# A recommender tower on one core: twelve tables found by matmul instead of ten, fewer gathers, and a new order of the work

## The chip, the cores and the metric

The kernel runs on one core of a Trainium2 chip. The metric is the device time of one execution in microseconds; the kernel before is given by the median of three runs. The core has TensorE (matmuls; PE in the profile, its weight loads PEld), VectorE (DVE), ScalarE (ACT), GpSimd (POOL) and SyncE (SP), which here only issues DMAs. Each engine works through its own instructions in the order of the program and waits on semaphores.

## The reference, cut to what matters

For each of 512 samples, 27 rows of 128 numbers are looked up, one in each of 27 tables (most of 1000, 1250 or 12500 rows). All pairs of these rows are multiplied (351 dot products), 16 dense numbers are appended, and three dense layers follow. All is fp32.

```python
e = jnp.stack([tbl_0[ids[:, 0]], ..., tbl_26[ids[:, 26]]], axis=1)      # 512 x 27 x 128
dot_products = jnp.einsum('bnd,bmd->bnm', e, e)
z = dot_products[:, c, r]                                               # r, c: below the diagonal, 351
h = jnp.concatenate([z, dense_ctx], axis=1)                             # 512 x 367
h = jnp.maximum(h @ W_top1 + b_top1, 0.0)                               # 367 -> 512
h = jnp.maximum(h @ W_top2 + b_top2, 0.0)                               # 512 -> 256
y = h @ W_top3                                                          # 256 -> 1
```

## The kernel before

The 512 samples are four tiles of 128 (`TILES`). The looked-up rows are needed as columns, with the 128 numbers of a row down the partitions (`rowsT`). They come there in two ways.

*Gathered.* GpSimd issues an indirect DMA for one table and one tile (L323): 128 rows into `rows`, which has buffers for two tiles. TensorE transposes four of them into one bank of PSUM (a "turn", L397), and ScalarE copies the bank into `rowsT` (L590).

*Found.* A table of 1000 rows is loaded whole into SBUF by SyncE (`raw`, 125 partitions of 8 rows, called chunks; three buffers). ScalarE rounds it to fp32r (`high`, L545, the "split"), VectorE takes the rest (`low`, L508). TensorE spreads the ids of the samples over the partitions (`spread_ids`, L345 and L349), and VectorE compares them with the row numbers: `marks`, 1 where partition and chunk hold the sample's row (L503; a unit is two chunks of 512 samples). In the first four jobs ScalarE makes the last unit, as Relu(1 − |id − row|), L559 and L566. A "find" then multiplies `high` and `low` with the marks, two matmuls for each chunk (L384), and ScalarE copies the result into `rowsT` (L582). A table is found for the samples from a given one on, and gathered for the tiles before.

```python
FOUND = [(1, 0), (2, 0), (8, 0), (12, 0), (15, 0), (17, 128), (18, 128), (22, 128), (23, 128), (25, 256)]
```

So five tables are found for all samples, four from sample 128 on, one from 256 on; gathered are 22, 18, 17 and 17 tables in the four tiles, 74 gathers.

For each tile follow the products ("gram", L414): one matmul of 27 columns for each sample, `rowsT` with itself, into four strips of 32 partitions, 128 matmuls in two halves. Each fp32 matmul is two instructions in the trace, each with a weight load: 256 matmul records a tile. VectorE transposes the result (L523); VectorE and ScalarE pick the pairs out of it (L529, L596, L599), TensorE turns them in three blocks ("pairs", L429), VectorE copies them to `zT` (L534). Then come layer 1 (12 matmuls, L446), layer 2 (8, L462) and layer 3 (2, L474), with ScalarE's activations between them (L606, L612, L617).

`steps()` lists the work of TensorE in order; VectorE and ScalarE walk the same list, each doing its part of a step. Results of finds and turns take turns in the two banks of `turn_ps` (ahead of the first product also in the two of `gram_ps`); the pairs and layers share the two banks of `chain`. WARM matmuls of the identity (L355) stand at the start and in two other places.

Of the kernel before, what the change touches and what calls it, by code (L numbers as in the profile page):

```python
# [36 lines left out]
P = 128  # L37
# [6 lines left out]
ROWS, ROWS_EACH = 1000, 8  # L44
TP = ROWS // ROWS_EACH
# [3 lines left out]
FOUND = [(1, 0), (2, 0), (8, 0), (12, 0), (15, 0), (17, 128), (18, 128), (22, 128), (23, 128), (25, 256)]  # L49
JOBS = [(s0, B - s0) for _, s0 in FOUND]  # L50
# [6 lines left out]
def chunks(n):  # L57
    return 1 << (MARK_SIZE // n).bit_length() - 1

UNITS = [(j, c, c + chunks(n)) for j, (_, n) in enumerate(JOBS) for c in range(0, ROWS_EACH, chunks(n))]

HELPED = 4
BY_ACT = [u for u in UNITS if u[0] < HELPED and u[2] == ROWS_EACH]
# [4 lines left out]

def units_of(j):
    return [u for u in UNITS if u[0] == j]
# [8 lines left out]
PLACES = [f for f in range(F) if f not in [x for x, _ in FOUND]] + [f for f, _ in FOUND[::-1]]  # L81
# [11 lines left out]
PER_BANK = BANK // P  # L93
GROUPS = [[range(g, min(g + PER_BANK, ng)) for g in range(0, ng, PER_BANK)] for ng in N_GATHERED]
TURN_BANKS = 2
# [7 lines left out]
PART_BLOCKS = [[0], list(range(1, BLOCKS))]  # L103
EARLY = P // K_STEPS + 1


WARM_ROWS = 6
WARM = 5
WARM_FIRST = 4
WARM_SECOND = 5  # L110


def steps():

    turns = [[("turn", i, g) for g in range(len(GROUPS[i]))] for i in range(len(TILES))]

    order = []
    first = NEEDED[0]
    for j in range(first):
        order += [("find", j), turns[0].pop(0)]
    order += turns[0][:-1] + turns[0][-1:]
    for i in range(len(TILES)):


        t = turns[i + 1] if i + 1 < len(TILES) else []
        lo, hi = NEEDED[i], NEEDED[min(i + 1, len(TILES) - 1)]  # L130
        cut = [lo + (hi - lo) * x // 3 for x in range(4)]
        f = [[("find", j) for j in range(cut[x], cut[x + 1])] for x in range(3)]
        l2 = [("l2", i - 1)] if 0 < i < len(TILES) - 1 else []
        l3 = [("l3", i - 1)] if i else []
        if i + 1 < len(TILES):
            order += [("gram", i, 0)] + t[:1] + [("gram", i, 1)] + l2 + f[0] + t[1:2] + l3
        else:
            order += [("gram", i, 0)] + l3 + [("gram", i, 1)]
        if i + 1 == len(TILES):
            order += [("warm", WARM)]  # L140
        order += [("pairs", i, 0)] + t[2:3] + [("pairs", i, 1)] + f[1]
        if i + 2 < len(TILES):
            order += t[3:4] + f[2] + t[4:] + [("l1", i)]
        else:

            order += [("l1", i)] + t[3:4] + [("l2", i)] + t[4:]
    order += [("l3", i)]
    return order
# [4 lines left out]
RING = [s for s in STEPS if s[0] in ("find", "turn")]  # L153
FIRST_RING = len([s for s in STEPS[:STEPS.index(("gram", 0, 0))] if s in RING])
LAST_FIRST_TURN = ("turn", 0, len(GROUPS[0]) - 1)
TURNS = [s for s in STEPS if s[0] == "turn"]


def marks_order():


    made, used, before = 0, 0, []
    for s in STEPS:
        n = min(len(UNITS), used + MARK_BUFS)
        before.append(UNITS[made:n])
        made = max(made, n)
        if s[0] == "find":
            used += len(units_of(s[1]))
    return before


def build(nc, ids, found_ids, tables, w1, w2, small, denseT, out):
    ctx = ExitStack()
    with ctx:
# [11 lines left out]
        rowsT = sb("rowsT", [P, B * F])  # L186
        rowsT_f = rowsT[:, :].rearrange("p (b f) -> p f b", f=F)

        raw = sb("raw", [TP, RAW_BUFS, ROWS_EACH * D])
        high = sb("high", [TP, SPLIT_BUFS, ROWS_EACH * D], F32R)  # L190
# [466 lines left out]
```

## Time and profile before

| | |
|---|---|
| median of the runs (three, 170.16 to 174.1) | 171.86 us |
| the profiled execution | 172.07 us |
| its span, first to last instruction | 170.3 us |
| mean granted clock of TensorE | 0.82 of full |
| TensorE busy | 106.3 us, 1500 matmul records |
| VectorE / ScalarE busy | 56.6 us / 62.1 us |
| GpSimd busy | 76.6 us, of it 75.8 us in 74 gathers |
| moved by DMA | 11.57 MB |

Busy time is the time in which an engine executes; TensorE's matmuls overlap, and their ends are modelled. An engine's idle time ahead of an instruction is put down to what ended it: another engine's instruction and line, or "issue" where the engine waited for nothing that the profile shows.

### The profile page before, as it was taken

Reading aid. Unit: us, or ns where it says so; the run is one execution under the profiler, and the core shown is the slowest. Engines: PE = TensorE matmul, PEld = TensorE weight load, DVE = VectorE, ACT = ScalarE, POOL = GpSimd, SP = SyncE. Lnnn points to the kernel's source line nnn. Section 1 sums busy time; section 2 is a strip of 40 time slices with the busy share of each in tenths; the row PEclk is TensorE's granted clock in tenths of the full one; section 3 lists DMA queues with packets and bytes.
Section 4 is the critical chain, followed back from the end, with each engine's and each line's share of the span. In section 5 each row is a group of like instructions: output and inputs, shape, how many; then the busy total and the mean of one; then the engine's idle time right before and its main releaser. Section 6 shows DMA issues by size and latency. Waiting matters only on the chain.

```text
span 170.3 us, 3361 instructions
## 1 busy us (share of the span) xinstructions
PE 106.3 (62%) x1500; PEld 86.1 (51%) x1500; DVE 56.6 (33%) x68; ACT 62.1 (36%) x90; POOL 76.6 (45%) x81
## 2 busy tenths in 40 slices
PE   6899999973220110000265968965786955897585
PEld 5676777762110000000244856965666945696583
DVE  5599999992000000000001396920031003100310
ACT  3297999770000000000020294405346521563132
POOL 4777787777777777774053067762000000000000
PEclk9999999998555555555555799996999998799999
DMA  3995655359731121211001011220000000000000
GB/s 99 277 220 158 166 161 152 83 154 275 215 95 50 46 62 46 61 47 46 0 15 50 0 29 48 52 55 24 4 4 0 0 8 0 4 0 4 4 4 0
DMA packets 5195, 11.57 MB, mean 68 GB/s; under 512 B 1840, under 2 KB 2352, under 8 KB 5180
## 3 DMA queue, kind: packets, MB, share of 16 engines
q1 hardware_dynamic: 2812, 6.49, 13.3%
q0 software_dynamic: 2368, 4.85, 11.2%
q8 instruction: 12, 0.20, 0.5%
q14 instruction: 3, 0.02, 0.1%
HBM read 11.34 MB, written 0.00 MB: 67 GB/s over the span
## 4 chain that ended last, share of the span: by engine, by line
PE 54%; issue 32%; ACT 8%; another core or an unknown queue 3%; DVE 2%; POOL 0%; DVEq 0%; POOLq 0%
PE turn_ps L384 16%; PE gram_ps L414 11%; PE chain L446 7%; PE gram_ps L384 5%; ACT rowsT L590 4%; PE chain L462 4%; PE turn_ps L397 4%; PE turn_ps L355 3%; PE ids_ps L349 2%; ACT high L545 1%; DVE gram L523 1%; PE chain L345 1%; ACT rowsT L582 1%; PE chain L429 1%
## 5 line engine op out<-in xcount | busy, mean ns | idle before, releaser
L323 POOL DMA_INDIRECT rows<-tbl,ids_sb x74 | 75.8, 1024 | 39.7 <-issue 21.3
L414 PE MATMUL gram_ps<-rowsT 128*27 128x27 f32 x1024 | 19.9, 200 | 49.6 <-issue 47.5
L414 PEld LDWEIGHTS gram_ps<-rowsT 128*27 128x27 f32 x1024 | 15.0, 111 | 55.0 <-issue 52.4
L590 ACT COPY rowsT<-turn_ps 128x512 f32<-128x512 f32 (+2 forms) x18 | 19.1, 1086 | 54.7 <-PE turn_ps L397 54.6
L503 DVE TENSOR_TENSOR marks<-ids_ps,row_no 125x1024 fp32r<-125x1024 f32 (+1 forms) x34 | 35.5, 1090 | 5.7 <-PE ids_ps L349 5.5
L523 DVE STREAM_TRANSPOSE gram<-gram_ps 128x864 f32<-128x864 f32 x4 | 4.3, 1082 | 89.8 <-PE gram_ps L414 89.8
L384 PE MATMUL turn_ps<-marks,high 125*128 125x384 f32 (+2 forms) x64 | 25.9, 410 | 2.8 <-ACT rowsT L590 1.7
L384 PE MATMUL turn_ps<-marks,low 125*128 125x384 f32 (+2 forms) x64 | 24.3, 385 | 0.0
L384 PEld LDWEIGHTS turn_ps<-marks,high 125*128 125x128 f32 x64 | 13.5, 211 | 6.2 <-issue 2.8
L446 PE MATMUL chain<-zT,w_sb 128*128 128x128 f32 (+1 forms) x96 | 13.6, 298 | 4.0 <-ACT h1T L606 3.3
L446 PEld LDWEIGHTS chain<-zT,w_sb 128*128 128x128 f32 (+1 forms) x96 | 12.6, 208 | 4.6 <-ACT h1T L606 3.5
L384 PEld LDWEIGHTS turn_ps<-marks,low 125*128 125x128 f32 x64 | 13.6, 213 | 1.0
L582 ACT COPY rowsT<-turn_ps 128x384 f32<-128x384 f32 (+2 forms) x8 | 8.1, 1016 | 16.0 <-PE turn_ps L384 11.0
L545 ACT CAST high<-raw 125x1024 fp32r<-125x1024 f32 x10 | 10.9, 1086 | 5.4 <-DMA raw<-tbl 5.4
L508 DVE TENSOR_TENSOR low<-raw,high 125x1024 fp32r<-125x1024 f32 x10 | 12.2, 1217 | 1.2 <-ACT high L545 1.2
L397 PE MATMUL turn_ps<-ident,rows 128*128 128x128 f32 x64 | 11.3, 295 | 2.0 <-issue 1.6
L397 PEld LDWEIGHTS turn_ps<-ident,rows 128*128 128x128 f32 x64 | 8.2, 151 | 3.1 <-issue 1.7
L462 PE MATMUL chain<-h1T,w_sb 128*128 128x128 f32 x64 | 8.8, 294 | 0.0
L606 ACT ACTIVATE h1T<-chain,small_sb 128x128 f32<-128x128 f32 x16 | 5.8, 367 | 7.4 <-PE chain L446 7.4
L462 PEld LDWEIGHTS chain<-h1T,w_sb 128*128 128x128 f32 x64 | 8.1, 204 | 0.1
L596 ACT COPY gram<-gram 128x182 f32<-128x182 f32 x4 | 1.4, 344 | 17.2 <-DVE gram L523 17.2
L355 PE MATMUL turn_ps<-ident 128*128 128x128 f32 x28 | 6.0, 384 | 1.5 <-POOL ident L312 1.5
(38 smaller groups left out, 78.6 us busy)
## 6 DMA issues: line engine op xcount, KB each, us to landing
raw<-tbl SPq DMA_DIRECT2D x10, 448.0 KB
rows<-tbl,ids_sb POOLq DMA_INDIRECT x74
raw<-tbl SPq DMA_DIRECT2D x10, 52.0 KB
w_sb<-w SPq DMA_DIRECT2D x2, 256.0 KB
w_sb<-w SPq DMA_DIRECT2D x1, 512.0 KB
w_sb<-w SPq DMA_DIRECT2D x1, 222.0 KB
ids_sb<-ids SPq DMA_DIRECT2D x1, 37.0 KB, 1.8
zT<-denseT SPq DMA_DIRECT2D x1, 32.0 KB
```

The source lines that it names most:

```text
L323: nc.gpsimd.indirect_dma_start(out=rows[0:n, i % ROW_BUFS, s, :], out_offset=None, in_=tables[PLACES[s]], in_offset=bass.IndirectOffsetOnA ...
L355: nc.tensor.matmul(bank[:, 0:P], ident[:, :], ident[:, :], start=True, stop=True)
L384: last = nc.tensor.matmul(bank[:, 0:n], part[:, i % SPLIT_BUFS, c * D:(c + 1) * D], mark_of(unit, c), start=c == 0 and part is high, stop= ...
L397: last = nc.tensor.transpose(bank[:, m * n:(m + 1) * n], rows[0:n, i % ROW_BUFS, s, :], ident[0:n, 0:n])
L414: last = nc.tensor.matmul(gram_ps[s * STRIP:s * STRIP + F, g, 0:F], places, places, start=True, stop=True)
L446: last = nc.tensor.matmul(chain[:, m % 2, m * P:m * P + n], w1_sb[0:K_IN[c], c, m * P:(m + 1) * P], zT[0:K_IN[c], c, b0:b0 + n], start=c = ...
L462: last = nc.tensor.matmul(chain[:, m % 2, m * P:m * P + n], w2_sb[:, c, m * P:(m + 1) * P], h1T[:, c, 0:n], start=c == 0, stop=c == M1 - 1)
L503: nc.vector.tensor_tensor(marks_of(unit), index.to_broadcast([TP, c1 - c0, n]), which.to_broadcast([TP, c1 - c0, n]), ALU.is_equal).then_i ...
L508: nc.vector.tensor_tensor(low[:, j % SPLIT_BUFS, :], raw[:, j % RAW_BUFS, :], high[:, j % SPLIT_BUFS, :].bitcast(F32), ALU.subtract).then_ ...
L545: nc.scalar.copy(high[:, k % SPLIT_BUFS, :], raw[:, k % RAW_BUFS, :]).then_inc(high_ready, 1)
L582: nc.scalar.copy(rowsT_f[:, place_of(i), b0:b0 + n], ring_bank(step)[:, 0:n]).then_inc(taken, 1)
L590: nc.scalar.copy(rowsT_f[:, group[0]:group[-1] + 1, b0:b0 + n], src.rearrange("p (f b) -> p f b", b=n)).then_inc(taken, 1)
```

## The change

`FOUND` gets a third number, the chunks. Ten tables of 1000 rows are now found for all samples, and two of 1250 rows (10 chunks on 125 partitions) from sample 128 on. Gathered are 17, 15, 15 and 15 tables, 62 gathers. ScalarE makes the last unit of marks of every table but the first, with two buffers for the distances.

The order is a written table of steps. Each find is two halves, with the subtraction for `low` in two halves too; the first half of table 1 is multiplied as it comes, in fp32, with no split. Each tile's products are four parts; layer 1 is five steps (the first block of all four outputs, then one step for each output), layer 2 two. All results take turns in three banks (`ring`), ahead of the first product also in those of `gram_ps`, and once the finds are over also in the three banks of the ids. `rowsT` has room for 28 places a sample instead of 27, and the copy of a turn writes runs of four. VectorE's transposition is cut in two, picking pairs in three pieces; ScalarE and VectorE share the copies to `zT` and layer 2's activation.

The ids of the found tables come by ScalarE's DMA queue; an activation of one column is ScalarE's first. The weights' loads are placed between those of the tables, behind tables 4 to 7.

In the order on TensorE, at the first tile's products, stood before this piece. (L355 are warm-ups, L397 turns, L414 products, L384 finds of 384 samples.)

```order
L355 MATMUL gram_ps<-ident 128x128 x6
L397 MATMUL gram_ps<-ident,rows 128x128 x2
L414 MATMUL gram_ps<-rowsT 27x27 x64
L397 MATMUL turn_ps<-ident,rows 128x128 x4
L414 MATMUL gram_ps<-rowsT 27x27 x64
L384 MATMUL turn_ps<-marks,high 128x384
```

On TensorE now, this stands from the second half of the last find on. (L485 are turns, L501 products, L516 pairs, L530 and L537 layer 1.)

```order
L474 MATMUL ring<-marks,low 128x384
L485 MATMUL ids_ps<-ident,rows 128x128 x8
L501 MATMUL gram_ps<-rowsT 27x27 x96
L516 MATMUL ids_ps<-ident,pairs 128x128
L516 MATMUL ring<-ident,pairs 128x128
L485 MATMUL ring<-ident,rows 128x128 x4
L516 MATMUL ring<-ident,pairs 95x128
L501 MATMUL gram_ps<-rowsT 27x27 x32
L485 MATMUL ids_ps<-ident,rows 128x128 x3
L530 MATMUL ids_ps<-zT,w_sb 128x128 x2
L530 MATMUL ring<-zT,w_sb 128x128 x2
```

The first tile's products, which stood behind five finds, now stand behind eleven, and the second tile's follow those of the first with one half of a find and two turns between; the first tile's pairs and layer 1 come after most of the second tile's products.

On ScalarE, at the fourth and fifth find, stood this. (L559 and L566 are the marks, L582 the copy of a find, L590 of a turn, L545 the split.)

```order
L559 ACTIVATE away<-chain,row_no 125x512 x2
L566 ACTIVATE marks<-away 125x1024
L590 COPY rowsT<-gram_ps 128x4x128
L582 COPY rowsT<-turn_ps 128x512
L545 CAST high<-raw 125x1024
L590 COPY rowsT<-turn_ps 128x4x128
L582 COPY rowsT<-gram_ps 128x512
```

Now ScalarE does this at the same place. (L681 and L694 are the marks, L715 the copy of a find, L667 the split, L727 the copy of a turn.)

```order
L727 COPY rowsT<-ring 128x128x4
L681 ACTIVATE away<-ids_ps,row_no 125x512 x2
L715 COPY rowsT<-ring 128x512
L694 ACTIVATE marks<-away 125x1024
L667 CAST high<-raw 125x1024
L727 COPY rowsT<-ring 128x128x4
```

The distances of a later table now stand ahead of the copy of a find and its marks behind, for every table and not the first four only, and the split of a table comes behind both.

The diff, cut to its core:

```diff
-FOUND = [(1, 0), (2, 0), (8, 0), (12, 0), (15, 0), (17, 128), (18, 128), (22, 128), (23, 128), (25, 256)]
-JOBS = [(s0, B - s0) for _, s0 in FOUND]
+FOUND = [(1, 0, 8), (2, 0, 8), (8, 0, 8), (12, 0, 8), (15, 0, 8), (17, 0, 8), (18, 0, 8), (22, 0, 8), (23, 0,
+         8), (25, 0, 8), (0, 128, 10), (3, 128, 10)]
+JOBS = [(s0, B - s0) for _, s0, _ in FOUND]
+CHUNKS = [c for _, _, c in FOUND]
...
-HELPED = 4
-BY_ACT = [u for u in UNITS if u[0] < HELPED and u[2] == ROWS_EACH]
+UNITS = [(j, c, c + chunks(n)) for j, (_, n) in enumerate(JOBS) for c in range(0, CHUNKS[j], chunks(n))]
...
+BY_ACT = [u for u in UNITS if u[0] >= 1 and u[2] == CHUNKS[u[0]]]
...
+IDS_BANKS, AWAY_BUFS = 3, 2
...
-TURN_BANKS = 2
+RING_BANKS = 3
...
-WARM_ROWS = 6
-WARM = 5
-WARM_FIRST = 4
-WARM_SECOND = 5
+MIDDLE = 2 * P // K_STEPS + 1
+WARM_FIRST = 5
+WARM_SECOND = 2
+GRAM_PARTS = 4
+
+
+ORDER = """
...
+find 10 1, gram 0 0, gram 0 1, find 11 0, gram 0 2, gram 0 3, find 11 1, turn 2 0, turn 2 1, gram 1 0
...
+"""
...
-        rowsT = sb("rowsT", [P, B * F])
...
+        rowsT = sb("rowsT", [P, B, F_PITCH])
...
-            sp.dma_start(fids[:, :], found_ids).then_inc(fids_in, 16)
...
-                    sp.dma_start(raw[p0:p1, k % RAW_BUFS, :], whole[p0:p1, :]).then_inc(raw_in[k % RAW_BUFS], 16)
+                    sp.wait_ge(low_ready, lows(k - RAW_BUFS))
+                    if k == RAW_BUFS:
+                        sp.wait_ge(marks_used, len(units_in(0, 0)))
+                whole = tables[f].rearrange("(p r) d -> p (r d)", r=c)
+                if k == 0:
+                    for h in range(2):
+                        d0, d1 = (x * D for x in chunks_in(k, h))
+                        for p0, p1 in ((0, TP_EVEN), (TP_EVEN, TP)):
+                            sp.dma_start(raw[p0:p1, k, d0:d1], whole[p0:p1, d0:d1]).then_inc(first_half_in[h], 16)
+                else:
+                    for p0, p1 in ((0, TP_EVEN), (TP_EVEN, TP)):
+                        sp.dma_start(raw[p0:p1, k % RAW_BUFS, 0:c * D],
+                                     whole[p0:p1, :]).then_inc(raw_in[k % RAW_BUFS], 16)
 ...
+                if k == 4:
+                    sp.dma_start(zT[DENSE_AT:DENSE_AT + DENSE, BLOCKS - 1, :], denseT).then_inc(dense_in, 16)
+                if 4 <= k < 4 + BLOCKS:
...
-            spread_ids(0)
-            spread_ids(1)
+            for j in range(IDS_BANKS):
+                spread_ids(j)
...
+                    half = step[2]
+                    bank = use_ring(("find", i)) if half == 0 else ring_bank(("find", i))
+                    if (i, half) == (0, 0):
+                        pe.wait_ge(first_half_in[0], 32)
+                    else:
+                        pe.wait_ge(low_ready, lows(i) - 1 + half)
+                    for unit in units_in(i, half):
...
                         for c in range(c0, c1):
+                            if (i, half) == (0, 0):
+                                last = nc.tensor.matmul(bank[:, 0:n], raw[:, 0, c * D:(c + 1) * D],
+                                                        mark_of(unit, c).bitcast(F32), start=c == 0, stop=False)
+                                continue
                             for part in (high, low):
                                 last = nc.tensor.matmul(
                                     bank[:, 0:n], part[:, i % SPLIT_BUFS, c * D:(c + 1) * D], mark_of(unit, c),
-                                    start=c == 0 and part is high, stop=c == ROWS_EACH - 1 and part is low)
+                                    start=c == 0 and part is high, stop=c == CHUNKS[i] - 1 and part is low)
                         last.then_inc(marks_used, 1)
 
...
-                    if step == LAST_FIRST_TURN:
-                        warm(WARM_ROWS, bank)
...
-                    half = step[2]
-                    if half == 0:
-
-                        pe.wait_ge(taken, in_ring)
+                    part = step[2]
+                    if part == 0:
+
+                        pe.wait_ge(taken, LAST_OF[i] + 1)
                         if i >= 1:
 
-                            pe.wait_ge(regrouped, i)
-                    for g in range(half * STRIP // 2, (half + 1) * STRIP // 2):
+                            pe.wait_ge(regrouped, 2 * i)
+                    for g in range(part * STRIP // GRAM_PARTS, (part + 1) * STRIP // GRAM_PARTS):
                         for s in range(n // STRIP):
-                            at = (b0 + s * STRIP + g) * F
-                            places = rowsT[:, at:at + F]
+                            places = rowsT[:, b0 + s * STRIP + g, 0:F]
                             last = nc.tensor.matmul(gram_ps[s * STRIP:s * STRIP + F, g, 0:F], places, places,
                                                     start=True, stop=True)
-                    if half == 1:
+                    if part == GRAM_PARTS - 1:
                         last.then_inc(products, 1)
 
...
+            def subtract(j, h):
+                dve.wait_ge(high_ready, j + 1)
+                d0, d1 = (x * D for x in chunks_in(j, h))
+                nc.vector.tensor_tensor(low[:, j % SPLIT_BUFS, d0:d1], raw[:, j % RAW_BUFS, d0:d1],
+                                        high[:, j % SPLIT_BUFS, d0:d1].bitcast(F32),
+                                        ALU.subtract).then_inc(low_ready, 1)
...
-                if kind == "gram" and more[0] == 1:
+                if kind == "gram" and more[0] == GRAM_PARTS - 1:
...
-                    nc.vector.transpose(gram[0:n, 0:F, :], gram_ps[0:n, :, 0:F].rearrange("p s j -> p j s"),
-                                        ).then_inc(regrouped, 1)
-
-                    dve.wait_ge(regrouped, i + 1)
-                    if i >= 1:
-                        dve.wait_ge(paired, 2 * i)
+                        dve.wait_ge(paired, BLOCKS * i)
+                    for j0, j1 in ((0, K_STEPS), (K_STEPS, F)):
+                        nc.vector.transpose(gram[0:n, j0:j1, :], gram_ps[0:n, :, j0:j1].rearrange("p s j -> p j s"),
+                                            ).then_inc(regrouped, 1)
+
+                    dve.wait_ge(regrouped, 2 * i + 2)
                     nc.vector.tensor_copy(pairs[0:n, 0:EARLY, :], window(n, 0, EARLY)).then_inc(early_ready, 1)
+                    dve.wait_ge(repeated, i + 1)
+                    nc.vector.tensor_copy(pairs[0:n, EARLY:MIDDLE, :],
+                                          window(n, EARLY, MIDDLE)).then_inc(middle_ready, 1)
...
+            nc.scalar.dma_start(fids[:, :], found_ids).then_inc(fids_in, 16)
+
+            act.wait_ge(ident_ready, 1)
+            nc.scalar.activation(h2T[:, 0, 0:1], ident[:, 0:1], ACT.Abs)
...
-                if kind == "find":
+                if kind == "find" and step[2] == 1:
                     b0, n = JOBS[i]
+                    if i + 3 < len(JOBS):
+                        distances(BY_ACT[i + 2])
                     act.wait_ge(marks_used, through(UNITS, i))
                     nc.scalar.copy(rowsT_f[:, place_of(i), b0:b0 + n],
-                                   ring_bank(step)[:, 0:n]).then_inc(taken, 1)
+                                   ring_bank(("find", i))[:, 0:n]).then_inc(taken, 1)
+                    if i + 2 < len(JOBS):
+                        mark(BY_ACT[i + 1])
+                    if i + SPLIT_BUFS < len(JOBS):
+                        split(i + SPLIT_BUFS)
...
-                    nc.scalar.copy(rowsT_f[:, group[0]:group[-1] + 1, b0:b0 + n],
-                                   src.rearrange("p (f b) -> p f b", b=n)).then_inc(taken, 1)
-                elif kind == "gram" and step[2] == 1:
-                    n = TILES[i][1]
-                    act.wait_ge(regrouped, i + 1)
+                    nc.scalar.copy(rowsT[:, b0:b0 + n, group[0]:group[-1] + 1],
+                                   src.rearrange("p (f b) -> p b f", b=n)).then_inc(taken, 1)
```

## Rows read from the trace of the kernel before

**Rows 1.** The page: busy tenths, granted clock, bytes moved, 40 slices of 4.26 us.
```profile
PE   6899999973220110000265968965786955897585
...
PEclk9999999998555555555555799996999998799999
...
GB/s 99 277 220 158 166 161 152 83 154 275 215 95 50 46 62 46 61 47 46 0 15 50 0 29 48 52 55 24 4 4 0 0 8 0 4 0 4 4 4 0
```

**Rows 2.** Busy us of each engine (x instructions) by stage; last row L414 alone.
```profile
38.70:84.60 45.90, 6.99 (x97) 4.45 (x97) 0.79 (x1) 0.01 (x1) 30.50 (x33) 0.53 0.31 86
...
117.00:135.50 18.50, 15.45 (x354) 13.83 (x358) 2.14 (x5) 8.60 (x16) 0.05 (x1) 0.92 0.02 6
135.50:155.00 19.50, 14.15 (x337) 12.28 (x336) 2.13 (x5) 8.97 (x17) 0.00 (x0) 0.91 0.01 3
155.00:170.30 15.30, 10.55 (x317) 9.08 (x317) 2.13 (x5) 3.64 (x11) 0.00 (x0) 1.00 0.01 3
...
119.60:124.60 5.00, 2.85 (x256) 2.53 (x256) 0.96 0.01 3
```

**Rows 3.** TensorE's timeline at L414: start, us, [idle before].
```profile
38.76 0.52 PE L414 MATMUL gram_ps<-rowsT 128*27 128x27 f32 x38 [1.37 <-ACT rowsT L590]
...
67.10 0.20 PE L414 MATMUL gram_ps<-rowsT 128*27 128x27 f32 x1 [2.60 <-issue]
...
84.60 0.62 PE L414 MATMUL gram_ps<-rowsT 128*27 128x27 f32 x32 [0.49 <-issue]
...
87.82 0.33 PE L414 MATMUL gram_ps<-rowsT 128*27 128x27 f32 x6 [0.41 <-issue]
```

**Rows 4.** GpSimd's gathers and one VectorE subtraction, in the timeline.
```profile
2.85 1.10 POOL L323 DMA_INDIRECT rows<-tbl,ids_sb  x1 [1.29 <-DMA ids_sb<-ids]
...
25.70 1.22 DVE L508 TENSOR_TENSOR low<-raw,high 125x1024 fp32r<-125x1024 f32 x1
...
25.80 1.94 POOL L323 DMA_INDIRECT rows<-tbl,ids_sb  x1 [0.30 <-issue]
...
78.01 0.94 POOL L323 DMA_INDIRECT rows<-tbl,ids_sb  x1 [0.31 <-issue]
86.54 0.95 POOL L323 DMA_INDIRECT rows<-tbl,ids_sb  x1 [7.59 <-PE turn_ps L397]
```

**Rows 5.** Lines by form: busy us, mean ns of one, idle before.
```profile
L503 DVE TENSOR_TENSOR marks<-ids_ps,row_no 125x1024 fp32r<-125x1024 f32 x18 | 21.2, 1216 | 1.7 <-PE ids_ps L349 1.6
...
L590 ACT COPY rowsT<-turn_ps 128x512 f32<-128x512 f32 x15 | 17.5, 1196 | 54.7 <-PE turn_ps L397 54.6
...
L503 DVE TENSOR_TENSOR marks<-ids_ps,row_no 125x768 fp32r<-125x768 f32 x16 | 14.4, 948 | 4.0 <-PE ids_ps L349 4.0
...
L508 DVE TENSOR_TENSOR low<-raw,high 125x1024 fp32r<-125x1024 f32 x10 | 12.2, 1217 | 1.2 <-ACT high L545 1.2
...
L545 ACT CAST high<-raw 125x1024 fp32r<-125x1024 f32 x10 | 10.9, 1086 | 5.4 <-DMA raw<-tbl 5.4
...
L559 ACT ACTIVATE away<-chain,row_no 125x512 f32<-125x512 f32 x8 | 5.1, 691 | 0.0
...
L566 ACT ACTIVATE marks<-away 125x1024 fp32r<-125x1024 f32 x4 | 4.2, 1059 | 0.1
```

**Rows 6.** The chain that ended last: start, us, what.
```profile
8.62 5.46 PE turn_ps L384 x12
...
26.10 2.75 PE gram_ps L384 x12
...
110.14 5.00 another core or an unknown queue
...
122.40 1.57 issue
```

**Rows 7.** TensorE's timeline: the warm-up matmuls.
```profile
5.53 2.50 PE L355 MATMUL turn_ps<-ident 128*128 128x128 f32 x10
...
35.34 1.50 PE L355 MATMUL gram_ps<-ident 128*128 128x128 f32 x12
```

More of the change, by code:

```diff
@@ L102 @@
 DENSE_AT = PAIRS_IN[-1]
-PART_BLOCKS = [[0], list(range(1, BLOCKS))]
 EARLY = P // K_STEPS + 1
-WARM_ROWS = 6
-WARM = 5
-WARM_FIRST = 4
-WARM_SECOND = 5
-def steps():
[L119 to L148, printed above, removed]
@@ new lines, with takes @@
+l2 1 1, pairs 2 1, pairs 2 2, turn 3 2, l3 1, l1 2 0, turn 3 3, l1 2 1, gram 3 0, gram 3 1, l1 2 2
+l1 2 3, l1 2 4, gram 3 2, gram 3 3, l2 2 0, l2 2 1, pairs 3 0, pairs 3 1, l3 2, pairs 3 2, l1 3 0
+l1 3 1, l1 3 2, l1 3 3, l1 3 4, l2 3 0, l2 3 1, l3 3
+"""
+def steps():
+    words = [w.split() for w in ORDER.replace("\n", ",").split(",") if w.strip()]
+    return [(kind, *(int(n) for n in at)) for kind, *at in words]
+STEPS = steps()
+def takes(step):
+    kind, i, *part = step
+    if kind == "find":
+        return [(kind, i)] if part[0] == 0 else []
+    if kind in ("l1", "l2"):
+        return [(kind, i, m) for m in range(M1 if kind == "l1" else M2)] if part[0] == 0 else []
+    return [] if kind == "gram" else [step]
@@ new lines, with in_ring @@
+RING = [use for s in STEPS for use in takes(s)]
+MOVED = [s for s in STEPS if s[0] == "turn" or s[0] == "find" and s[2] == 1]
+TURNS = [s for s in STEPS if s[0] == "turn"]
+def in_ring(moved):
+    return RING.index(moved[:2] if moved[0] == "find" else moved)
+LAST_OF = [max(e for e, s in enumerate(MOVED)
+               if (s[1] <= i if s[0] == "turn" else JOBS[s[1]][0] <= TILES[i][0])) for i in range(len(TILES))]
+FIRST_RING = max(in_ring(s) for s in MOVED[:LAST_OF[0] + 1]) + 1
+LAST_OF[0] = max(e for e, s in enumerate(MOVED) if in_ring(s) < FIRST_RING)
@@ new lines, in _ @@
+                    if part == 0:
+                        if i == 0:
+                            pe.wait_ge(w1_in, 16 * (BLOCKS + 1))
+                            pe.wait_ge(dense_in, 16)
+                        banks = [use_ring(use) for use in takes(step)]
+                        wait_z(i, 0)
+                        for m in range(M1):
+                            nc.tensor.matmul(banks[m][:, 0:n], w1_sb[0:K_IN[0], 0, m * P:(m + 1) * P],
+                                             zT[0:K_IN[0], 0, b0:b0 + n], start=True, stop=False)
+                    else:
+                        m = part - 1
+                        for c in range(1, BLOCKS):
+                            if m == 0:
+                                wait_z(i, c)
+                            last = nc.tensor.matmul(ring_bank(("l1", i, m))[:, 0:n],
@@ L616, in _ @@
                     act.wait_ge(l3_done, i + 1)
[L617 removed]
+                    nc.scalar.copy(y_sb[0:1, b0:b0 + n], ring_bank(step)[0:1, 0:n]).then_inc(y_ready, 1)
 def kernel(**inputs):
```

348 lines of the change are left out of this document (203 added, 145 removed).

## The prediction

> **What bounds the kernel now.** I read the page's busy slices first. TensorE works from about 8 us to 38 us, is almost empty until about 85 us while its granted clock reads a half, and then works in bursts to the end [rows 1]. The table by stage says the same in numbers: of the 45.9 us from 38.70 to 84.60 TensorE is busy 6.99, VectorE 0.79, ScalarE 0.01, GpSimd 30.50 [rows 2]. So 46 of 170.3 us belong to one place. The timeline of TensorE shows which: the products of the first tile (L414, "gram"). 38 of its small matmuls go out in 0.52 us, then they come singly, with 2.60 us of "issue" ahead of one at 67.10, until 32 leave together at 84.60 [rows 3]. Nothing in the program waits there: no semaphore stands between these matmuls, and later the same work (256 matmul records, one tile) fits into 5.0 us [rows 2].
>
> What differs from the later tiles is GpSimd. Its gathers run from 2.85 to 78.95 without a break, and the matmuls come free 5.6 us after the last of them ends; the next gathers start at 86.54, and beside them the matmuls again come in packets, 6 at a time with 0.41 us of "issue" ahead [rows 3, 4]. From 120 us on no gather runs, and the same matmuls have only single pauses (1.57 us at 122.40) [rows 6]. I take it that a burst of small matmuls is held back while gathers are in flight. The trace shows when, not why. The 5.00 us at 110.14, which the chain puts down to "another core or an unknown queue", also lie beside gathers [rows 6]. The large matmuls of the finds before 38 us run beside gathers without such pauses.
>
> The second bound is GpSimd itself: 74 gathers at 0.94 us and 0.30 us between them [rows 4].
>
> **The profiled execution** took 172.07 us, its span is 170.3, so 1.8 us lie outside. The median of the runs shown is 171.86; I take the two as equal. About 2% is what a measurement of this kernel can tell from no change.
>
> **The change, part by part.**
>
> *Start.* Ids come on ScalarE's queue, the functions are loaded by a dummy call, and each table's ids are spread once instead of twice. The matmuls of find 0 now begin at 8.62 us [rows 6], after the split (ScalarE 1.086, VectorE 1.217 for a whole table [rows 5]); its first half no longer needs one. No row shows an fp32 matmul of 512 columns. Below it lies the pair (high, low) that it replaces: 0.46 us at the pace of 26.10, 0.91 at that of 8.62 [rows 6]. Above it lie the warm-ups, fp32 matmuls of 128 columns with 2 records each: 10 records in 2.50 us early, 12 in 1.50 later [rows 7], that is 0.25 to 0.50 us per matmul and four times that for 512 columns, 1.0 to 2.0 us. Four of them cost 1.8 to 8 us; I take 6.5, since everything this early runs at the slow pace. Begun at 6.5 us, the half ends at 13 and the other half 2 us later: find 0 ends near 14.5 (13 to 17), against some 16 now (8.62 and 5.46 for 12 matmuls, then 4 more).
>
> *Finds.* Ten tables of 8 chunks and 512 samples and two of 10 chunks and 384 samples, where five and five smaller ones stood. Each of the ten costs VectorE 3 marks of 1.216 and two half subtractions (a whole one 1.217), 4.9 us; ScalarE 2 distances of 0.691, a mark of 1.059, a split of 1.086, a copy of 1.196 and 0.8 of a turn copy (0.69 to 1.196, as its writes are now runs of four), 5.3 to 5.7 us, less some 0.5 us by which neighbours overlap [rows 5]; TensorE 2.75 for 12 matmuls and 0.92 for 4, some 0.8 for ids and turn, 4.5 us [rows 6]. All three are close; I take 5.0. Nine tables after find 0 end at 59.5; find 10 has 4 marks of 0.948 and 1.5 us of subtraction, 5.3 us. So the first tile's products start near **65 us** instead of 38.76 [rows 3]. These 26 us don't come on top: they go into the stretch in which TensorE now sits empty beside gathers.
>
> *Gathers.* 62 of 1.25 us are 77.5 us from 2.85. A gather that starts inside a subtraction is stretched: 1.94 us instead of 0.94 at 25.80, under the subtraction at 25.70 [rows 4]. The subtractions are now halves, so a start falls into one less often and loses less; I take 0.25 us per table, 3 us for twelve, between nothing and 0.5 per table. The last gather ends at **83.5 us** (80.4 to 86.4). The Trainium skill, SBUF — State Buffer, "Who interferes with whom", says that a VectorE operation on two tensors did not hold up GpSimd's DMAs, only a copy did; the row at 25.80 speaks against it, and by the page the gathers would end 3 us earlier than I take.
>
> *Products and find 11.* From 65 us to the end of the gathers the stall should stand. At the pace of 87.82 (6 matmuls per 0.74 us) TensorE gets through about 190 of this tile's 256 by 84 us; at that of the first stretch, which let 97 through in 45.9 us, through fewer than 100 [rows 2, 3]. It comes free after the last gather by between 1 us, as after the four gathers from 86.54, and 5.6 us: 84.5 to 89. Left then are 1 to 3.5 us of products and one or two halves of find 11 (40 matmuls of 384 columns, 3.5 us at full clock, 7 at half). TensorE has find 11 behind it at **92 us** (88 to 97).
>
> *The rest.* What follows (turns of tiles 2 and 3, products of tiles 1 to 3, three layers of four tiles) stands in the kernel before from 117 us to the end: 53.3 us, in which TensorE is busy 15.45, 14.15 and 10.55, together 40.2 [rows 2]. The difference, 13 us, is pauses inside the products and waits for copies and transpositions. The new order puts layer 1 of one tile between the products of others, cuts VectorE's transposition in two, and spreads the results over three banks of the ring and three of the ids. Every matmul, copy and activation of these layers is still there. With every wait gone it is 40 us, with none gone 53; I take 47, half. The cover is always another tile's work, so the last tile's chain stays bare.
>
> The Trainium skill, Runtime: NRT & Kernel Launch, "Instruction fetch mechanics", says that instructions come in blocks fetched ahead, a crossing being mostly hidden. By that pauses like the 1.57 us at 122.40 would not be, and the rest would come nearer to 40 us; the row shows one.
>
> **The sum.** 92 + 47 = 139 us of span, and 1.8 outside it: **141 us**. All the low ends give 88 + 40 + 1.8 = 130; all the high ends 97 + 53 + 1.8 = 152.
>
> **Rivals.**
>
> *The stall does not come back.* The products are cut into four parts with find 11 between, and no load of tables or weights should run beside them any more, as one did from 38 to 50 us (275, 215 and 95 GB/s [rows 1]). Against it: the stretch at 87.82 had no such load (15 to 50 GB/s) and still stalled. Then products (5.0) and find 11 (3.5) end at 73.5; the last gather lands by 86, and the turns of tile 3 come only some 25 us after 73.5, so TensorE sets the end: 73.5 + 47 + 1.8 = **122 us**. The Trainium skill, SBUF — State Buffer, "Who interferes with whom", says that TensorE never waits for anyone at that memory; by that this rival would be the rule, and the row at 67.10 speaks against it if the memory is what is contended. Chance 0.17.
>
> *The stall begins among the finds: slower than before.* Finds too are streams of matmuls beside gathers, and the finds before 110.14 were followed by 5.00 us of delay. If TensorE falls to a matmul per 2.8 us, as near 67 us, in find k, it comes free at 89 and still has 11 − k finds of 4.75, products 5, find 11 3.5, the rest 47, and 1.8: 146.3 + 4.75 × (11 − k). That is above 172 when more than five are left, that is if it begins before find 6, near 40 us; from find 3 on it would be 184. Against it: the 12 matmuls from 26.10 take 2.75 us with gathers beside them. Chance 0.04.
>
> *The new order hides nothing and the slow pace holds.* 97 + 53 + 1.8 = 152, and with gathers 3 us later 155. Chance 0.11.
>
> **How the numbers follow.** My forecast, 130 to 152, has the remaining 0.68, with 141 as its middle. To hold 8 in 10 the range takes in the case without a stall: 119 to 153. All cases but the second rival are faster by over 2%; a part of it is within: faster 0.94, within 2% 0.02, slower 0.04.
>
> **What would show it.** Find 0 should end by 15 us, then a table every 5 us, the products of tile 0 start near 65 us; from there small matmuls with "issue" ahead of them, until 1 to 6 us after the last gather; gathers done by 84 us; no pause over 3 us after that; 47 us from find 11 to the end. Wrong would be products of tile 0 within 5 us (then 122), a stall that outlasts the gathers, or pauses above 1 us among the finds.

## The result and the profile after

The changed kernel takes **145.47 us** (median of ten runs, 144.01 to 147.44) against 172.22 for the kernel before on the same chips: a ratio of 0.850, with a 95% interval of 0.845 to 0.855. The prediction was 141 us, range 119 to 153. The profiled execution took 145.28 us, its span is 143.5. Times here and below are medians of all executions of a kernel, which lie up to some 4% apart, and ratios compare the faster ones alone, as the slower ones mostly show a lower granted clock.

The page of the changed kernel, 40 slices of 3.59 us, answers to [rows 1]:

```profile
PE   5999898999999999712111110299869499997993
...
PEclk9999999999999999985555555559999959999999
...
GB/s 91 253 191 187 111 218 250 204 191 260 155 184 211 139 135 59 55 48 43 55 55 55 55 54 54 2 5 5 5 5 0 5 5 5 0 0 5 5 5 1
```

TensorE is busy from the start to 59 us, almost empty at half its clock to 93, and busy again to the end. The hole is still there: 34 us long instead of 46, and later, since six more finds stand ahead of it. The table by stage (as in [rows 2]: busy us and instructions of TensorE, its weight loads, VectorE, ScalarE, GpSimd; granted clock, DMA share, GB/s):

```profile
8.60:59.00 50.40, 48.47 (x216) 36.29 (x214) 50.40 (x57) 44.95 (x59) 40.07 (x34) 1.00 0.63 171
59.00:93.20 34.20, 6.14 (x80) 3.60 (x79) 3.27 (x5) 0.87 (x1) 22.68 (x24) 0.56 0.18 48
93.20:101.60 8.40, 8.29 (x205) 7.67 (x205) 1.61 (x4) 1.60 (x4) 0.00 (x0) 0.75 0.02 4
101.60:143.50 41.90, 34.61 (x978) 31.72 (x978) 8.35 (x24) 15.07 (x42) 0.00 (x0) 0.96 0.01 3
```

80 records get through in the 34.2 us of the second row; the third row, without a gather, has 205 in 8.4 us. All 800 DMA packets from 59.0 to 93.2 us belong to the gathers, and none to the queue that brings instructions (the next of those moves after 94.2, when TensorE is free already), so it isn't a block of its program that TensorE waits for there. TensorE's timeline at the first tile's products (L501) shows how they go, against [rows 3]:

```profile
59.01 0.68 PE L501 MATMUL gram_ps<-rowsT 128*27 128x27 f32 x41
...
62.29 0.25 PE L501 MATMUL gram_ps<-rowsT 128*27 128x27 f32 x4 [1.18 <-issue]
...
88.32 0.20 PE L501 MATMUL gram_ps<-rowsT 128*27 128x27 f32 x1 [2.60 <-issue]
...
93.23 0.82 PE L501 MATMUL gram_ps<-rowsT 128*27 128x27 f32 x49 [0.46 <-issue]
97.78 1.27 PE L501 MATMUL gram_ps<-rowsT 128*27 128x27 f32 x128
```

Packets that shrink to single matmuls, then, 4.5 us after the last gather, 49 records at once; between 93 and 98 us stands half of find 11, and the second half of the products takes 1.27 us. Gathers (L389) and VectorE's half subtractions (L591), against [rows 4]:

```profile
18.49 0.95 POOL L389 DMA_INDIRECT rows<-tbl,ids_sb  x1 [0.30 <-issue]
19.55 0.68 DVE L591 TENSOR_TENSOR low<-raw,high 125x512 fp32r<-125x512 f32 x1
19.74 1.31 POOL L389 DMA_INDIRECT rows<-tbl,ids_sb  x1 [0.30 <-issue]
21.28 0.68 DVE L591 TENSOR_TENSOR low<-raw,high 125x512 fp32r<-125x512 f32 x1
21.35 1.43 POOL L389 DMA_INDIRECT rows<-tbl,ids_sb  x1 [0.30 <-issue]
...
56.53 0.95 POOL L389 DMA_INDIRECT rows<-tbl,ids_sb  x1 [0.30 <-issue]
56.67 0.68 DVE L591 TENSOR_TENSOR low<-raw,high 125x512 fp32r<-125x512 f32 x1
...
87.78 0.94 POOL L389 DMA_INDIRECT rows<-tbl,ids_sb  x1 [0.30 <-issue]
```

A gather that starts while a subtraction runs is stretched, by 0.36 and 0.48 us; one that starts ahead of it (56.53) is not. From 12 to 55 us three gathers, two of them stretched, take as long as one table on VectorE (4.6 us), so each half subtraction meets a start. The rest of the answers, to [rows 5 to 7]: the subtraction and the copy of a turn by form, the start, and the chain.

```profile
L591 DVE TENSOR_TENSOR low<-raw,high 125x512 fp32r<-125x512 f32 x21 | 14.2, 677 | 0.0
...
L727 ACT COPY rowsT<-ring 128x512 f32<-128x512 f32 x8 | 4.7, 590 | 1.1 <-PE ring L485 1.1
```

```profile
5.10 0.64 PE L439 MATMUL ring<-ident 128*128 128x128 f32 x4
5.93 3.67 PE L470 MATMUL ring<-marks,raw 125*128 125x512 f32 x8 [0.18 <-DVE marks L608]
9.96 0.50 PE L474 MATMUL ring<-marks,high 125*128 125x512 f32 x1 [0.35 <-issue]
```

```profile
101.60 1.80 PE gram_ps L501 x115
103.41 2.02 issue
...
110.25 1.42 PE gram_ps L501 x96
111.66 2.05 issue
```

### The profile page after: what moved, and what is told of

Same layout as the page of the kernel before. It is cut to its first block, busy times and chain, and to the rows that moved or that the text cites. A ratio compares the mean times of both kernels' runs of the same rounds, so it can differ in the third digit from the quotient of the medians.

```text
span 143.5 us, 3474 instructions
## 1 busy us (share of the span) xinstructions
PE 104.4 (73%) x1500; PEld 84.3 (59%) x1500; DVE 70.0 (49%) x97; ACT 67.5 (47%) x112; POOL 68.0 (47%) x70
## 4 chain that ended last, share of the span: by engine, by line
PE 70%; issue 25%; DVE 2%; ACT 2%; POOL 0%; POOLq 0%; DVEq 0%; ACTq 0%
PE ring L474 21%; PE gram_ps L501 11%; PE gram_ps L474 11%; PE ring L555 4%; PE ids_ps L537 3%; PE ring L485 3%; PE ring L470 3%; PE ids_ps L530 2%; PE ids_ps L433 2%; PE ring L439 2%; PE ring L537 2%; PE ring L565 2%; PE ids_ps L555 1%; PE ids_ps L485 1%; DVE marks L608 1%
## 5 line engine op out<-in xcount | busy, mean ns | idle before, releaser
L389 POOL DMA_INDIRECT rows<-tbl,ids_sb x62 | 67.1, 1083 | 19.9 <-issue 18.6
L501 PE MATMUL gram_ps<-rowsT 128*27 128x27 f32 x1024 | 16.2, 195 | 31.1 <-issue 30.9
L501 PEld LDWEIGHTS gram_ps<-rowsT 128*27 128x27 f32 x1024 | 12.6, 106 | 35.3 <-issue 34.2
L474 PE MATMUL ring<-marks,high 125*128 125x512 f32 (+1 forms) x64 | 26.5, 415 | 1.6 <-issue 1.6
L474 PE MATMUL ring<-marks,low 125*128 125x512 f32 (+1 forms) x64 | 25.0, 390 | 0.0
L474 PEld LDWEIGHTS ring<-marks,high 125*128 125x128 f32 x64 | 12.8, 200 | 7.1 <-issue 4.9
L591 DVE TENSOR_TENSOR low<-raw,high 125x512 fp32r<-125x512 f32 (+1 forms) x23 | 16.1, 700 | 0.0
L681 ACT ACTIVATE away<-ids_ps,row_no 125x512 f32<-125x512 f32 (+1 forms) x22 | 13.6, 678 | 3.9 <-PE ids_ps L433 3.9
L474 PEld LDWEIGHTS ring<-marks,low 125*128 125x128 f32 x64 | 12.8, 199 | 1.5
L474 PE MATMUL gram_ps<-marks,high 125*128 125x512 f32 x32 | 13.3, 416 | 0.4 <-issue 0.4
L667 ACT CAST high<-raw 125x1024 fp32r<-125x1024 f32 (+1 forms) x11 | 12.1, 1098 | 2.1 <-DMA raw<-tbl 2.1
L474 PE MATMUL gram_ps<-marks,low 125*128 125x512 f32 x32 | 12.6, 394 | 0.0
L694 ACT ACTIVATE marks<-away 125x1024 fp32r<-125x1024 f32 (+1 forms) x11 | 11.8, 1069 | 0.3 <-PE ring L474 0.3
L715 ACT COPY rowsT<-ring 128x512 f32<-128x512 f32 (+1 forms) x8 | 8.8, 1100 | 0.9 <-issue 0.8
L727 ACT COPY rowsT<-ring 128x512 f32<-128x512 f32 (+2 forms) x11 | 6.0, 559 | 2.2 <-PE ring L485 2.2
```

The lines of the kernel that those rows point to most:

```text
L389: nc.gpsimd.indirect_dma_start(out=rows[0:n, i % ROW_BUFS, s, :], out_offset=None, in_=tables[PLACES[s]], in_offset=bass.IndirectOffsetOnA ...
L474: last = nc.tensor.matmul(bank[:, 0:n], part[:, i % SPLIT_BUFS, c * D:(c + 1) * D], mark_of(unit, c), start=c == 0 and part is high, stop= ...
L501: last = nc.tensor.matmul(gram_ps[s * STRIP:s * STRIP + F, g, 0:F], places, places, start=True, stop=True)
L591: nc.vector.tensor_tensor(low[:, j % SPLIT_BUFS, d0:d1], raw[:, j % RAW_BUFS, d0:d1], high[:, j % SPLIT_BUFS, d0:d1].bitcast(F32), ALU.sub ...
L667: nc.scalar.copy(high[:, k % SPLIT_BUFS, 0:CHUNKS[k] * D], raw[:, k % RAW_BUFS, 0:CHUNKS[k] * D]).then_inc(high_ready, 1)
L681: last = nc.scalar.activation(away[:, j % AWAY_BUFS, (c - c0) * n:(c - c0 + 1) * n], ids_ps[0:TP, j % IDS_BANKS, 0:n], ACT.Abs, bias=row_n ...
```

## The experiments

The theory: TensorE is held while GpSimd's gathers are in flight, so the end of the gathers sets the time. Rivals: the first tile's products are slow by themselves; any DMA traffic does it; GpSimd's work as such does it.

**Products that wait for the gathers** (e1).

```diff
                     if part == 0:
+                        if i == 0:
+                            for s in range(N_GATHERED[3]):
+                                pe.wait_ge(row_in[1][s], 32)
                         pe.wait_ge(taken, LAST_OF[i] + 1)
```

> TensorE waits for the last gather of the fourth tile before the first tile's products; nothing else is changed. If gathers in flight are what holds the products back: they begin near 91 us, take 4 to 6 us, and the time is 142 to 148 us, the same as now, since the 34 us that they spend now bring nothing. If it lies in the first tile's products themselves (their first execution, their place in the program): they again take over 15 us, and the time is above 155 us.

Measured: 146.03 us (145.69 to 146.76), ratio to the kernel before 0.850 [0.844, 0.856]. TensorE's timeline:

```profile
90.62 0.69 PE L503 MATMUL gram_ps<-rowsT 128*27 128x27 f32 x40 [31.55 <-DMA rows<-tbl,ids_sb]
92.00 0.20 PE L503 MATMUL gram_ps<-rowsT 128*27 128x27 f32 x1 [0.70 <-issue]
...
93.42 1.26 PE L503 MATMUL gram_ps<-rowsT 128*27 128x27 f32 x86 [0.47 <-issue]
```

31.6 us of waiting cost nothing: what TensorE does from 59 to 90 us in the changed kernel saves no time. The hold lasts beyond the landing: the last rows are there at 90.6, the matmuls are free at 93.4, as in the changed kernel.

**Something else beside the later products** (e2 to e5). All four are e1 with one addition once the first tile's products are done; the core of e2:

```diff
+            pool.wait_ge(products, 1)
+            for x in range(RAW_BUFS * MOST):
+                nc.gpsimd.indirect_dma_start(
+                    out=raw[0:TP, x // MOST, x % MOST * D:(x % MOST + 1) * D], out_offset=None,
...
```

In e3 it is `sp.dma_start` of 112 rows instead, two in flight; in e4 `nc.gpsimd.memset(raw[0:TP, x % RAW_BUFS, :], 0.0)`; in e5 the gathers of e2, each followed by `nc.gpsimd.memset(away[:, x % AWAY_BUFS, :], 0.0)`.

> As the kernel that waits, and once the first tile's products are done GpSimd issues 30 more gathers of 125 rows into buffers that are free by then (no result changes). If gathers in flight hold the products: those of the later tiles stall too until the last of these gathers is done, 30 to 38 us later, that is near 130 us; the time is 160 to 185 us. If only the first tile is sensitive: 143 to 150 us.

> As the kernel that waits, and once the first tile's products are done SyncE issues 30 loads of 112 rows of 512 bytes, two in flight at a time, into the same buffers, where the other kernel gathers. If it is GpSimd's indirect DMAs that hold the products: the later tiles' products take 5 to 7 us as now, and the time is 142 to 149 us. If any such traffic does it: 155 us and more, as beside the gathers.

> As the kernel that waits, and once the first tile's products are done GpSimd writes zeros into the free buffers, 30 times 1280 numbers a partition, where the other kernel gathers: GpSimd is busy and uses its port to the memory, but issues no DMA. If it is the DMAs that hold the products: 144 to 149 us. If it is GpSimd's work as such: the later tiles' products come in packets and the time is above 155 us.

> As the kernel with 30 gathers beside the later products (179.34 us), with a write of 1024 zeros a partition by GpSimd after each gather, so that the gathers are about half as dense. If any gather in flight holds the products to packets of 5 or 6 records: they are held for twice as long, and the time rises to 185 us or more. If what counts is how dense the gathers come: the products run freely between them, and the time falls to 150 to 170 us.

Measured, in one execution each: e2 179.34, e3 146.21, e4 147.25, e5 184.64 us. The same stretch, 101.2 to 140 us, by stage, columns as above: first e2, then e3, e4, e5.

```profile
101.20:140.00 38.80, 21.87 (x299) 16.05 (x298) 1.94 (x7) 3.06 (x8) 29.80 (x25) 0.56 0.18 41
```

```profile
101.20:140.00 38.80, 33.53 (x971) 30.88 (x970) 8.00 (x23) 15.27 (x41) 0.00 (x0) 0.96 0.17 48
```

```profile
101.20:140.00 38.80, 32.42 (x960) 29.65 (x959) 9.38 (x24) 14.30 (x39) 35.13 (x30) 0.96 0.01 3
```

```profile
101.20:140.00 38.80, 31.89 (x929) 28.58 (x928) 9.66 (x21) 12.29 (x35) 34.30 (x32) 0.91 0.12 28
```

Gathers let 299 of TensorE's records through; loads of consecutive rows of the same size, with more bytes moved (48 against 41 GB/s), let 971 through, and GpSimd's writes 960. So it is the gathers, not traffic as such and not GpSimd's work as such; what in a gather does it (its queue, its scattered rows, or how many are in flight) these runs don't separate. The last row was the surprise. By its time e5 bears out "any gather"; but that time is the last of its 30 gathers, which end near 176 us and for which the kernel waits. TensorE is done long before, with 929 records where e2 has 299:

```profile
146.01 0.60 PE L579 MATMUL ring<-h2T,small_sb 128*1 128x128 f32 x4 [0.33 <-ACT h2T L768]
```

A gather every 2.47 us hardly holds TensorE (its last matmuls start at 146.0 us, in e1 at 141.4), one every 1.50 us lets less than a third of the records through: **the density decides**. The time of e5 was no test of that, its trace is.

**What stretches the gathers** (s1, s2). The term of the forecast that missed most. s1 gives VectorE's subtraction an operand from PSUM and puts it ahead of the marks; s2 leaves the operand in SBUF and has s1's order alone.

```diff
+                one = ids_ps[0:TP, j % IDS_BANKS, 0:1]
...
-                                        high[:, j % SPLIT_BUFS, d0:d1].bitcast(F32),
+                                        one.to_broadcast([TP, d1 - d0]),
...
+                if c0 in (0, HALF[j]) and (j, c0) != (0, 0):
+                    subtract(j, int(c0 != 0))
                 which = row_no[CHUNKS[j]][0:TP, c0:c1].rearrange("p (c o) -> p c o", o=1)
```

> The changed kernel, with the subtraction on VectorE taking its second operand from one column of PSUM and not from SBUF (this leaves out the right low part); it stands ahead of the marks, not behind. If the gathers are stretched by VectorE operations with both inputs in SBUF: all 62 come every 1.25 us, the last ends near 80.5 us instead of 88.7, and the time is 135 to 140 us. If something else stretches them (the marks, the loads of tables): the last ends at 87 to 90, the time is 143 to 148 us.

> The changed kernel with the subtraction ahead of the marks, with both inputs in SBUF as it was: the control for the one-input kernel (150.62 us, gathers of 0.95 us, a stall among the finds from 22 to 48 us). If the stall among the finds came from gathers that were no longer stretched: here it is away, gathers are stretched as before, last gather near 88.7, time 144 to 148 us. If it came from the order of VectorE: the stall is here too, and the time is 149 us or more.

Measured: s1 150.62 us (149.32 to 154.61), ratio 0.870 [0.862, 0.879]; s2 146.06 (two executions). In s2 the 62 gathers take 67.6 us, as in the changed kernel, and the last ends at 89.1. In s1 the gathers and TensorE's finds read:

```profile
L389 POOL DMA_INDIRECT rows<-tbl,ids_sb x62 | 59.0, 951 | 34.4 <-issue 17.1
```

```profile
22.54 0.40 PE L474 MATMUL gram_ps<-marks,high 125*128 125x512 f32 x1
24.45 0.39 PE L474 MATMUL gram_ps<-marks,low 125*128 125x512 f32 x1 [1.51 <-issue]
...
35.65 0.59 PE L474 MATMUL gram_ps<-marks,high 125*128 125x512 f32 x1 [3.40 <-issue]
...
48.25 0.59 PE L474 MATMUL gram_ps<-marks,low 125*128 125x512 f32 x1 [1.52 <-issue]
48.64 0.63 PE L433 MATMUL ids_ps<-fids_r,pick 128*128 128x512 f32 x1
```

Every gather takes 0.95 us: the stretch comes from subtractions with both operands in SBUF, as the first theory said. The time went the other way, and neither theory had that: gathers that come every 1.25 us stall the *finds*, from 22.5 to 48 us, big matmuls, one at a time. GpSimd, whose buffers come free by turns, then stops too, and its last gather ends at 95 instead of 88.7. The stretch costs the gathers 8 us and, by s1 against s2, keeps the finds from this stall. Density is not all of it: in s1 itself the finds run beside gathers every 1.25 us from 3 to 22.5 us, and again from 49 to 68, so a dense series holds large matmuls only after it has gone on for a while. How long, no run here measures.

**More tables, fewer gathers, and pauses** (f15, f15_paced, f16_paced). f15 finds tables 6, 10 and 11 too and puts the first tile's products behind all finds; the paced kernels add, in GpSimd's loop, a pause after every third gather (f15, first behind the 37th) or every second (f16, which finds table 13 too, first behind the 35th):

```diff
+                    if AT_ID[i] + s >= PACE_FROM and (AT_ID[i] + s) % PACE_EVERY == 0:
+                        nc.gpsimd.memset(idle[:, :], 0.0).then_inc(paced, 1)
+                        pauses += 1
+                        pool.wait_ge(paced, pauses)
```

> Three more tables of 1250 rows found from sample 128 on, 53 gathers instead of 62; the finds and the turns of tiles 2 and 3 stand ahead of the first tile's products. If gathers set when the products come free: last gather near 80.2 (2.99 and 53 times 1.25, 11 us of stretch), products free by 4.5 us after it, 84.7, done at 87.3, then 38 to 42 us: 127 to 131 us. If the finds are the longer (4.6 us each, 15 of them and 11 turns end at 79 or later) or stall beside the gathers: 133 us or more.

> The kernel with fifteen tables (142.4 us, a stall of finds 11 and 12 from 66 to 81 us once its gathers came every 1.25 us), with a write of 1024 zeros a partition by GpSimd after every third gather from the 35th on. If what stalls TensorE is gathers in dense succession: the finds go on without a stall and end near 80 us, the last gather ends near 84 instead of 78.3, the first tile's products start at 80 to 86, and 49 us are left from there as before: 131 to 137 us. If any gather in flight is enough, or the stall has another cause in tables 11 and 12: the stall stays and ends with the later gathers, 146 to 150 us.

> Sixteen tables found, 50 gathers, with the same write after every second gather from the 35th on. By the first theory: finds without a stall, one table of 4.9 us more than with fifteen, gathers done near 81 us, products from 84 to 86 us, 47 to 49 us left: 133 to 137 us. By the second: a stall until 84 us with four tables still to come, 150 us or more.

Measured: f15 142.4 us (140.92 to 145.04), ratio 0.828 [0.818, 0.838]; f15_paced 133.72 (131.71 to 134.97); f16_paced 158.03 (155.17 to 159.27). In f15's profiled execution (145.04 us, the slowest of six) the last gather ends at 78.3, earlier than expected, but find 11 is followed by this on TensorE:

```profile
66.03 0.34 PE L475 MATMUL ring<-marks,low 125*128 125x384 f32 x1
81.09 1.12 PE L486 MATMUL ring<-ident,rows 128*128 128x128 f32 x4 [14.73 <-ACT rowsT L716]
```

and the copy it waits for, on ScalarE, waits in turn for the signal of those matmuls, as the distances ahead of it (L682) waited for that of the ids, which TensorE had spread at 62.74 ("remote" in the profile):

```profile
74.56 1.05 ACT L682 ACTIVATE away<-ids_ps,row_no 125x384 f32<-125x384 f32 x2 [6.41 <-remote]
...
80.18 0.86 ACT L716 COPY rowsT<-ring 128x384 f32<-128x384 f32 x1 [4.56 <-remote]
```

The matmuls ended at 66.4; the copy starts at 80.2, 1.9 us after the last gather. So beside gathers not only TensorE's instructions are late, but also what other engines do on its signals; whether the signal or the waiting engine is held, the trace doesn't tell. f15's gathers have come unstretched since 54.9 us (the subtractions of tables with 10 chunks fall otherwise). With pauses there the finds go on and the products start at 80.7 instead of 94.4; the theory of density holds, at 133.7 against 131 to 137. f16_paced's 158.03 us lies where the second theory put it, but neither foresaw its stall: it begins at 27 us, far ahead of the first pause at 57. At 24 us the subtractions fell out of step with the gathers, which from there on come every 1.25 us; VectorE had waited 1.40 us for TensorE just before, so what slipped first isn't shown.

```profile
27.47 0.39 PE L483 MATMUL gram_ps<-marks,high 125*128 125x512 f32 x1 [0.59 <-issue]
29.65 0.59 PE L483 MATMUL gram_ps<-marks,low 125*128 125x512 f32 x1 [1.80 <-issue]
```

So it says nothing of its pauses, but that the common rhythm of gathers and subtractions, which protects the finds, is fragile. Why it was lost in this kernel wasn't tried.

**Pauses alone, in the changed kernel** (a_paced, a_paced_each). The same lines, after every second gather, or half as long after each, with the first pause behind the 37th.

> The changed kernel with one thing added: from the 36th gather on, when VectorE's subtractions no longer stretch them, GpSimd writes 1024 zeros a partition after every second gather. The last gather then ends near 102 us instead of 88.7. If it is dense gathers that stall the small matmuls: the first tile's products start at 59 us as now but go through in 4 to 10 us instead of 34, find 11 ends near 70, the later tiles' products and layers run beside the paced gathers, and only the last turn of the fourth tile waits for the last gather (104 us, and 16.5 us from there to the end): 122 to 134 us. If any gather holds them: products free only near 106 us, 155 us or more.

> As the changed kernel with a write of 1024 zeros after every second gather (125.75 us), with a write of 512 zeros after every gather instead: the same share of the time without a gather, in gaps half as long. If only the density of the gathers counts: 122 to 129 us, products of the first tile from 59 to about 69 us. If TensorE catches up in a gap only once it has lasted some tenths of a microsecond: the products stay in packets of 5 or 6 records, 7 per us, the first tile's take 20 us or more, and the time is 135 us or more.

Measured: **125.75 us** (122.39 to 126.28) and **125.55 us** (124.05 to 125.62); the second has a ratio to the kernel before of 0.729 [0.722, 0.736]. GpSimd and TensorE in a_paced, beside the first tile's products:

```profile
59.02 0.57 PE L509 MATMUL gram_ps<-rowsT 128*27 128x27 f32 x44
...
60.74 0.26 PE L509 MATMUL gram_ps<-rowsT 128*27 128x27 f32 x6 [0.46 <-issue]
61.49 0.79 PE L509 MATMUL gram_ps<-rowsT 128*27 128x27 f32 x69 [0.49 <-issue]
```

```profile
60.22 0.95 POOL L393 DMA_INDIRECT rows<-tbl,ids_sb  x1 [0.30 <-issue]
61.16 0.97 POOL L398 MEMSET idle<- 128x1024 f32 x1
62.40 0.95 POOL L393 DMA_INDIRECT rows<-tbl,ids_sb  x1 [0.27 <-POOL idle L398]
...
100.19 0.95 POOL L393 DMA_INDIRECT rows<-tbl,ids_sb  x1 [0.27 <-POOL idle L398]
```

Packets of 6 while gathers follow one another, 69 records in the pause. The first tile's products, with find 11 between them, are through at 69 us instead of 99, though the last gather ends 12.4 us later, at 101.1; that is now early enough for the turns that need it. Half pauses after each gather do the same, so the length of the gap (0.55 or 0.97 us) made no difference that these runs show. Four lines of GpSimd's program are worth 20 us; both kernels beat the changed one.

## Why the prediction was right, and where it was not

*The stall moves, finds fill the hole.* Right, and shown: the products start at 59.0, the finds lie where TensorE sat empty, the stall ends 4.5 us after the last gather (forecast 1 to 5.6). e2, e3 and e4 tell that gathers cause it, which the trace of before could only suggest. The rival without a stall is out; the rival with a stall among the finds, given 0.04, was nearer than I took it: s1, f15 and f16_paced fall into it. The changed kernel escapes by its stretched gathers, as s1 against s2 shows; the forecast knew of no such escape, so that part was luck. The chances didn't add up either: with 0.04 for the one case that isn't faster, faster should have been 0.96.

*Gathers done at 83.5 us (80.4 to 86.4).* **The step that failed.** They end at 88.7. The term is "0.25 us per table, between nothing and 0.5": measured is 0.36 + 0.48 = 0.84 us for each of some ten tables, 8 us in all (62 gathers are 67.1 us of GpSimd's time, 59.0 in s1). I took shorter subtractions to be met less often; instead the two periods lock, and each half meets a start. The Trainium skill, SBUF — State Buffer, "Who interferes with whom", says that a VectorE operation on two tensors did not hold up GpSimd's DMAs; 1.31 and 1.43 us here against 0.95 in s1 say that it does. The same section says that whoever issues first blocks the other; the gather at 56.53, ahead of its subtraction and of 0.95 us, agrees, but the subtraction behind it isn't longer for it (0.68 us, as elsewhere).

*Find 11 behind TensorE at 92 us (88 to 97).* Missed, mainly as its consequence: find 11 ends at 100.6, two turns behind it at 101.6. Gathers 5.2 us later; and the products went at the slower of the two paces I had named, 80 records by 93.2 and not 190, so that 8.4 us of products, find 11 and those turns came behind the stall.

*47 us from there (40 to 53).* 41.9 from 101.6, or 43 with the two turns, which the forecast counts here. This hides the miss above: 92 + 47 = 139 against 101.6 + 41.9 = 143.5 us of span. That the sum came within 5 us is in part luck, two misses of opposite sign. Of the 53.3 us before, 13.1 were idle and 40.2 busy [rows 2]; now 7.3 and 34.6. The idle part fell by about half, as taken. The busy part was sized wrong: the stage of before holds the last find (16 matmuls from 130.51 to 132.5), which I had counted in the term ahead, and ten warm-up matmuls (1.38 us from 159.70) that the new order no longer has there. The other 2 us or so I can't place. Two pauses of 2 us stand inside gather-free products (103.41, 111.66); the Trainium skill, Runtime: NRT & Kernel Launch, "Instruction fetch mechanics", calls the crossing of instruction blocks mostly hidden. In the changed kernel a packet of the instruction queue moves just ahead of either pause (between 103.0 and 103.25, and 111.25 and 111.5), but others have no pause behind them (115.0, 133.0), so whether these are such crossings stays open.

*Start and pace of the finds.* The fp32 half took 3.67 us, not 6.5 (bounds 1.8 to 8); a table came every 4.6 us, not 5.0. VectorE, busy through all 50.4 us of the first row of the table by stage, set that pace: its three marks and two half subtractions, 5.0 us by their sum, each begin a little before the one ahead has ended. ScalarE, for which I had counted up to 5.7, did not come to it, as its copies of turns took 0.59 us instead of up to 1.20. So the products started at 59, not 65. That gained nothing: e1 starts them at 90.6 and takes as long.

## What to carry to other kernels

When TensorE's instructions come singly with "issue" ahead of them and nothing in the program waits, look at what GpSimd has in flight, and see how long after its last gather the hold ends. Dense indirect gathers beside TensorE are dear in a way that neither engine's busy time shows; a pause of half a microsecond between them can be worth more than fewer of them (125.6 us with 62 gathers, 142.4 with 53). A pace that one engine sets by chance for another, as the subtractions did here, is lost at the next edit and is better written down.

## What the runs showed of the hardware that was not expected

- A series of gathers of 128 rows every 1.25 us stalls TensorE, after a while large matmuls too (1.4 us or more from one to the next in s1, from 22.5 us on); one of 125 rows every 2.47 us costs little, and a pause of 0.97 us after each second one lets it catch up; hardware queue loads at 48 GB/s cost nothing (971 records against 971 without). The Trainium skill, SBUF — State Buffer, "Who interferes with whom", says that DMA never contends with a compute engine; e3 agrees for loads; e2 (299 records) shows TensorE held beside gathers all the same, by what isn't shown.
- The hold outlasts the gathers: 4.5 us after the last one's end in the changed kernel, 2.8 us after its rows had landed in e1.
- Other engines' steps that wait for TensorE come late beside gathers too: in f15 13.8 us pass from the end of find 11's last matmul to ScalarE's copy of it, 11.0 of them in two such waits (6.41 and 4.56).
- What it is in the chip that gathers share with TensorE's instructions and with the steps that wait for it stays open; no run here looks at it.
